# Moving the first V weights ahead of the last two context tiles

**Trace summary.** The page is one execution under the profiler, slowest core; times in us unless marked ns, Lnnn a source line. Parts: engine busy times, 40 slices in busy tenths (PEclk is TensorE's granted clock), DMA queues, the critical chain, the costliest instruction groups (busy, mean ns, idle before and its releaser), DMA issues.

```text
span 577.8 us, 8923 instructions
## 1 busy us (share of the span) xinstructions
PE 555.1 (96%) x2918; PEld 449.9 (78%) x2918; DVE 460.1 (80%) x795; ACT 293.2 (51%) x594; POOL 332.7 (58%) x253
## 2 busy tenths in 40 slices
PE   5999899999989999999999999999999999998995
PEld 4987789887777787877787877877778787876784
DVE  4677685767887788887597977989788798899965
ACT  4451343344476255627564664675557366544503
POOL 0163424215348879797968677686776859425023
PEclk9999999999999999999999999999999999999999
DMA  8760606062516011310321041031105101210003
GB/s 300 257 199 19 199 4 200 18 195 44 182 37 219 0 38 48 135 36 1 109 75 37 0 164 36 18 109 73 36 0 181 36 0 39 73 37 0 2 1 145
DMA packets 30037, 47.71 MB, mean 83 GB/s; under 512 B 5876, under 2 KB 14324, under 8 KB 30008
## 3 DMA queue, kind: packets, MB, share of 16 engines
q1 hardware_dynamic: 30008, 47.34, 24.8%
HBM read 36.85 MB, written 10.49 MB: 82 GB/s over the span
## 4 chain that ended last, share of the span: by engine, by line
PE 70%; DVE 11%; POOL 5%; ACT 5%; issue 4%; DMA 3%; SPq 1%; DVEq 0%; ACTq 0%
PE bank L568 20%; PE bank L569 19%; PE bank L570 19%; PE bank L766 4%; PE bank L783 4%; DVE rope_tmp L1431 2%; POOL wide_lo L2087 2%; PE bank L574 2%; ACT rope_tmp L1034 2%; DMA raw<-in_L_xattn_Wq 1%; POOL rope_tmp L2147 1%; DMA q_mem<-in_L_xattn_Wv 1%; PE bank L976 1%; DVE mid_lo L1431 1%; DVE late L1431 1%
## 5 line engine op out<-in xcount | busy, mean ns | idle before, releaser
L2147 POOL TENSOR_TENSOR rope_tmp<-rope_tmp,sinT 128x512 f32<-128x512 f32 x64 | 84.3, 1322 | 79.1 <-ACT rope_tmp L1034 79.1
L568 PE MATMUL bank<-wide_hi,mid_hi 128*128 128x512 f32 x320 | 125.8, 393 | 0.7 <-POOL wide_lo L2087 0.5
L570 PE MATMUL bank<-wide_hi,mid_lo 128*128 128x512 f32 x320 | 124.7, 390 | 0.0
L569 PE MATMUL bank<-wide_lo,mid_hi 128*128 128x512 f32 x320 | 124.7, 390 | 0.0
L2087 POOL TENSOR_TENSOR wide_lo<-raw,wide_hi 128x512 fp32r<-128x512 f32 x64 | 88.1, 1399 | 16.5 <-ACT wide_hi L1034 16.0
L1034 ACT ACTIVATE rope_tmp<-bank 64x512 f32<-64x512 f32 x100 | 59.4, 594 | 61.8 <-PE bank L570 44.3
L568 PEld LDWEIGHTS bank<-wide_hi,mid_hi 128*128 128x128 f32 x320 | 60.1, 188 | 16.1 <-issue 2.1
L570 PEld LDWEIGHTS bank<-wide_hi,mid_lo 128*128 128x128 f32 x320 | 60.1, 188 | 12.8
L569 PEld LDWEIGHTS bank<-wide_lo,mid_hi 128*128 128x128 f32 x320 | 60.1, 188 | 12.0
L1034 ACT ACTIVATE mid_hi<-bank 128x512 fp32r<-128x512 f32 x64 | 33.2, 603 | 69.4 <-PE bank L783 67.9
L1431 DVE TENSOR_TENSOR mid_lo<-bank,mid_hi 128x512 fp32r<-128x512 f32 x64 | 40.1, 682 | 30.0 <-ACT mid_hi L1034 30.0
(11 more groups left out here) (172 smaller groups left out, 1183.0 us busy)
## 6 DMA issues: line engine op xcount, KB each, us to landing
raw<-in_L_xattn_Wq SPq DMA_DIRECT2D x8, 1024.0 KB, 5.7
raw<-in_L_xattn_Wo SPq DMA_DIRECT2D x16, 512.0 KB, 3.8
k_scratch<-k_rot SPq DMA_DIRECT2D x4, 1024.0 KB, 5.4
v_now<-v_scratch SPq DMA_DIRECT2D x8, 512.0 KB, 3.3
v_scratch<-turned SPq DMA_DIRECT2D x14, 256.0 KB, 2.4
k_rot<-k_scratch SPq DMA_DIRECT2D x7, 512.0 KB, 6.2
raw<-in_ctx SPq DMA_DIRECT2D x8, 256.0 KB, 4.9
q_mem<-in_L_xattn_Wv SPq DMA_DIRECT2D x4, 512.0 KB, 7.0
```

Source lines behind the costliest of these rows:

```text
L568: pe.matmul(dst, lhs[0], rhs[0], start=first, stop=False, skip_group_check=goes_on)
L569: pe.matmul(dst, lhs[0], rhs[1], start=False, stop=False, skip_group_check=goes_on)
L570: return pe.matmul(dst, lhs[1], rhs[0], start=False, stop=last, skip_group_check=goes_on)
L2147: pool.tensor_tensor(swapped[:, b, :], swapped[:, b, :], sinT[:, t * UTOK:(t + 1) * UTOK], ALU.mult).then_inc(rope_sin, 1)
```

**Old kernel.**

| what | value |
|---|---|
| median of 3 runs | 578.17 us (577.45 to 579.79) |
| profiled execution: its time, its span | 579.6 us, 577.8 us |
| TensorE busy | 555.1 us, 96% of the span |
| VectorE, ScalarE, GpSimd busy | 460.1, 293.2, 332.7 us |
| granted TensorE clock, mean | 0.996 of full |
| one ScalarE copy of a ctx tile (128x512) | 0.60 us in the timeline |
| DMA between 4.0 and 13.3 us | mean busy share 0.99 and more, 318 to 376 GB/s |

**Computes.**

```python
k = (key @ Wk).reshape(nb, q_len, KVH, D).transpose(0, 2, 1, 3)
v = (value @ Wv).reshape(nb, q_len, KVH, D).transpose(0, 2, 1, 3)   # key = value = ctx
cos = cos_t[position_ids][:, None]
sin = sin_t[position_ids][:, None]
k = k * cos + _rotate_half(k) * sin
```

**Change tried.** The first load of Wv is issued between the ctx tiles 5 and 6. ScalarE and VectorE split it ahead of the ctx tiles 6 and 7. On TensorE the transposes of tile 6 stay ahead of the first V projection, those of tile 7 stand behind it, and the first projection waits for six split tiles; all eight are waited for after `project_v(0, 2)`.

```diff
             sp.dma_start(ident, consts[:, C_IDENT:C_BLOCKS]).then_inc(d_ident, 16)
-            for n in range(TILES):
+            for n in range(6):
                 load_ctx(n)
             load_pair(wv_raw, wv, 0, d_wv)
+            for n in range(6, TILES):
+                load_ctx(n)
...
-            for n in range(TILES):
+            for n in range(7):
                 transpose_ctx(n)
-            pe.wait_ge(tr_dve, TILES)
+            pe.wait_ge(tr_dve, 6)
             project_v(0, 0, first=True)
+            transpose_ctx(7)
             project_v(0, 1)
             project_v(0, 2)
+            pe.wait_ge(tr_dve, TILES)
             pe.wait_ge(table_split, 1)
...
-            for n in range(TILES):
+            for n in range(6):
                 ctx_hi(n)
             act.wait_ge(d_wv, 16)
             for c in range(CH):
                 copy(wv_hi[:, c, :], wv_raw[:, c, :]).then_inc(wv0_hi_done, 1)
+            for n in range(6, TILES):
+                ctx_hi(n)
             copy_v(0, 0)
...
-            for n in range(TILES):
+            for n in range(6):
                 ctx_lo(n)
             for c in range(CH):
                 dve.wait_ge(wv0_hi_done, c + 1)
                 lo_part(wv_lo[:, c, :], wv_raw[:, c, :], wv_hi[:, c, :]).then_inc(wv0_split, 1)
+            for n in range(6, TILES):
+                ctx_lo(n)
 
             dve.wait_ge(d_pos, 16)
```

**Predicted.** TensorE was taken to wait for VectorE, idle 2.01 us before V. Of a possible 3 us (earlier start plus 1.7 us of slow clock), about 0.6 stays after the new table wait: 577.6 us, range 576.0 to 579.2.

**Effect.** Change in run time: +0.69%.

| | before | with the change |
|---|---|---|
| median, 6 runs each | 578.52 us (577.33 to 579.79) | 582.23 us (580.51 to 584.93) |
| ratio, 95% interval | | 1.0069 (1.0048 to 1.0089) |
| profiled execution: its time, its span | 579.6 us, 577.8 us | 584.93 us, 583.1 us |
| first V matmul starts | 13.27 us | 12.30 us |
| VectorE starts on the positions | 14.05 us | 18.89 us |

The kernel is 0.7% slower, some 4 us. The profiled execution with the change is the longest of the six (the others took 580.51 to 582.48 us), and the one of before lies near the top of its own; so the rows tell where time goes, and the times of all runs tell how much.

A forecast was written before the change was run, and what follows sets the result against it.

The forecast's parts named there:

- The first V matmul: On TensorE: starts near 12.0 instead of 13.27 us, as two ctx subtractions of 0.63 us each leave the wait before it.
- The slow clock behind the first wait: After TensorE's 2.01 us idle before V: clock 0.57 over 4.0 us, costing 1.7 us; may vanish with a shorter idle time.
- VectorE was to be held up by tile 7: VectorE, in order, subtracts tile 7, transposed behind 24 matmuls, before the positions; subtraction done at about 16.9 us.
- TensorE's wait for the table: TensorE arrives at 21.3 us, the table is ready near 22.8 instead of 20.0 us: a wait of 1.5 us.
- The first V projection: On TensorE ahead of tile 7's transposes: 2.8 us, from 8.5 us for three V projections without the slow clock.
- a possible case, at some 1 us: If the slow stretch returns, tile 7 slips some 1 us more; table matmuls begin about 0.4 us later than before.
- The 5.92 us from the positions to the table's split: Time from the start of the positions to the end of the table's split, used to put the table near 22.8 us.
- A second stretch of slow clock behind the new wait: After TensorE's wait for the table: another 1.7 us, 580.3 us in all; slower by over 0.5% given 0.05.
- Whatever the table's matmuls lost: TensorE has almost no gaps from the first V weight's split to 45 us, so a gain there should last to the end.

**Why the prediction was wrong.**

The prediction was 577.6 us, no change within 0.5%, with a range of 576.0 to 579.2. The kernel took 582.23 us against 578.52, a ratio of 1.0069 (1.0048 to 1.0089).

The main cause of the slowdown is a wait that the prediction had named and sized too small. ctx tile 7 is now transposed behind the 24 matmuls of the first V projection, VectorE in its own order subtracts it before it touches the positions, and TensorE then waits for the table made from them. With that one subtraction moved behind the table's work on VectorE, and all else of the change kept, the kernel took 577.42 us, 0.9983 of before (0.9967 to 0.9999). With the transposes of tile 7 alone put back ahead of the V projection, it took 577.29 us, 0.9979 (0.9962 to 0.9996). The wait is so long because VectorE's work on the positions now falls beside GpSimd's split of the K weights: with tile 7 left late and that split alone held back until the table was ready, the kernel took 579.08 us, 1.0011 of before (0.9996 to 1.0026).

Point by point:

- The first V matmul was to start near 12.0 us; it started at 12.30. Right, though in other executions with the same programs up to there it started between 11.21 and 13.33 us.
- The slow clock behind the first wait was called possible to vanish, and the sum took its 1.7 us as gained. In this execution they were not: TensorE was to come to the table at 21.3 us and came at 23.35. This gain was uncertain for another reason too. Of 31 later runs of the kernel before, 14 took 578.19 us or less, 12 of them at a mean granted clock of 0.999, and 17 took 578.90 us or more, 15 of them at 0.994 to 0.997. So many executions of before seem not to have this stretch; that it makes the difference is not shown, as only one of them, at 579.6 us, has its profile kept.
- VectorE was to be held up by tile 7. Right as a mechanism.
- TensorE's wait for the table was to be 1.5 us, the table being ready near 22.8 us. This step failed: the wait was 3.73 us, and the table was ready near 27.0 us. Two terms were too small, and the second is the one that made the wait:
  - The first V projection was reckoned at full clock, 2.8 us. Its matmuls of 256 columns ran at half pace until 16.3 us, so the subtraction of tile 7 ended at 18.97 us instead of 16.9, 2.1 us late. The prediction had this as a possible case, at some 1 us. It held up TensorE as much as the table (23.35 us instead of 21.3), so it made both late and the wait hardly longer.
  - The 5.92 us from the positions to the table's split were carried over unchanged, without a look at what GpSimd does in their new place. They took 8.09 us, because one one-hot operation now ran beside GpSimd's split of the K weights and took 2.66 instead of 0.48 us. Before, that split began at 22.39 us, well after the table was ready at 19.97. With GpSimd's split alone held back until the table was ready, the operation took 0.48 us, and the wait fell to 1.55 us, about the 1.5 us forecast.
- A second stretch of slow clock behind the new wait stood in the prediction as its strongest way to a slower kernel, at 1.7 us and 580.3 us in all. It came: the 16 table matmuls took 5.30 instead of 3.73 us, the first of them at a granted clock of half (0.51 from 26.50 to 30.00 us) after the idle 3.73 us. With 14 unused matmuls put into that wait they took 4.00 us at full clock. The kernel then took 581.15 us, a ratio of 1.0056 (1.0033 to 1.0080) against 1.0069 (1.0048 to 1.0089), so the mechanism is shown by the trace, its share of the time is not.
- Whatever the table's matmuls lost was to last to the end. Right: they started 3.63 us late and took 1.57 us longer, 5.2 us, and the span of the profiled execution grew by 5.3.

The terms close: 22.8 us expected for the table, plus 2.1 for the late subtraction, plus 2.2 for the slow one-hot operation, make 27.1 us; the 1.5 us expected for the wait plus the same 2.2 make 3.7.

On what GpSimd did to VectorE there is a row in the Trainium skill, "GPSIMD Engine Reference", section 1, Specifications: the SBUF interfaces are shared with VectorE, with contention for VectorE's instructions in a two-port mode or with two SBUF inputs. The trace fits it: the one-hot operation (fp32 from SBUF to SBUF) was held up, while the mask's reduction, which has one input, took 2.28 us before with GpSimd idle and 2.28 us beside GpSimd's 2.41 us when the split was held back. That the one-hot operation ran in a two-port mode is shown by no run here.

**What to carry to other kernels.**

When work is moved behind something long on one engine, follow it into every engine that takes it up in program order: the cost lies in what stands behind it there, here position work that needed nothing of tile 7. A duration read from the trace holds for the neighbours it had then; before a chain is shifted by some microseconds, look at what the other engines run in its new place, here GpSimd beside VectorE. A wait on TensorE has a second price where the clock falls after it: here it fell behind a wait of 3.73 us and not behind one of 1.55, so the two differed by more than their length.

**What the runs showed of the hardware that was not expected.**

A VectorE operation beside a GpSimd one was not slowed in proportion but held up nearly to GpSimd's end: in the changed kernel GpSimd ran from 22.14 to 24.51 us, and the one-hot operation, which takes 0.48 us alone, from 22.14 to 24.80. With the unused matmuls in TensorE's wait, GpSimd ran from 21.41 to 24.15 us. One one-hot operation that started with it took its usual 0.48 us, and the next was held up, from 21.81 to 24.43. Both times the held operation ended 0.3 us behind GpSimd's.

The record of the granted clock said 1.00 from 12.30 to 16.30 us of the changed kernel, with 19 matmuls there, and 1.00 from 17.40 to 21.40 us, with 36. These two rows of single V matmuls from each stretch show the same:

```profile
14.14 0.41 PE L572 MATMUL bank<-mid_hi,wide_lo 128*128 128x256 f32 x1
14.36 0.41 PE L570 MATMUL bank<-mid_hi,wide_hi 128*128 128x256 f32 x1
...
17.57 0.28 PE L571 MATMUL bank<-mid_lo,wide_hi 128*128 128x256 f32 x1
17.69 0.28 PE L572 MATMUL bank<-mid_hi,wide_lo 128*128 128x256 f32 x1
```

They start 0.22 and 0.12 us apart. The first pace is that of half clock: before, at 15.94 and 16.15 us, the same matmuls started 0.21 us apart where the record says 0.50:

```profile
16.00:16.50 0.50, 0.50 (x4) 0.50 (x4) 0.40 (x1) 0.00 (x0) 0.00 (x0) 0.50 1.04 330
```

The Trainium skill, "TensorE: Matmul & The Clock Gate", section "Seeing it yourself", warns that clock records in a trace have been seen to be unreliable; the trace agrees. Whether the first V matmuls ran slow differed between executions: with GpSimd's split held back they did until 15.6 us, and with tile 7 moved on VectorE, with its transposes moved, or with the unused matmuls they ran at full pace from the first. Why is open.
